# A two-layer cross-attention and expert kernel: a first exponential, a product copied by halves, and a product moved in the order

### Which function is being tuned?

```python
# B = 128 sequences of 64 tokens, 128 features; 8 heads of 64 dimensions
scale = HEAD_DIM ** (-0.5)
q = (x @ Wq).reshape(B, N, NUM_HEADS, HEAD_DIM).transpose(0, 2, 1, 3)
k = (context @ Wk).reshape(B, M, NUM_HEADS, HEAD_DIM).transpose(0, 2, 1, 3)
v = (context @ Wv).reshape(B, M, NUM_HEADS, HEAD_DIM).transpose(0, 2, 1, 3)
attn = jax.nn.softmax(jnp.einsum('bhnd,bhmd->bhnm', q, k) * scale, axis=-1)
out = jnp.einsum('bhnm,bhmd->bhnd', attn, v)
out = out.transpose(0, 2, 1, 3).reshape(B, N, INNER)
return out @ Wo + bo
...
x = x + _L0_xattn_ref(_layernorm(x, axis=-1), ctx_1024, ...)
x = x + _L0_ffn_ref(_layernorm(x, axis=-1), ...)      # 16 experts, 4 chosen
x = x + _L1_xattn_ref(_layernorm(x, axis=-1), ctx_1024, ctx_1024, ...)
x = x + _L1_ffn_ref(_layernorm(x, axis=-1), ...)      # 8 experts, 2 chosen
```

### What does the change do?

Before its first step ScalarE applies one exponential to a one-element column that GpSimd has set to zero. The eight products of combine are issued half by half instead of pair by pair, and each half raises its own signal; ScalarE and VectorE take A_hi and A_lo in two pieces of 128x512 instead of one of 128x1024. k0 0 waits for the first piece of A_lo and k0 1 for the second. Combine 1 comes after k0 1 in the order. The counts of the later waits on the same semaphores are raised to fit (prep_a 3 to 4 and 4 to 5, prep_v 2 to 3), and those lines are left out.

```diff
 def first_keys(t):
 
-    steps = [("ctx_split", 0), ("combine", 0), ("combine", 1)] if t == 0 else []
-    steps += [("ln_stats", 1), ("k0", 0), ("k0", 1), ("ln_apply", 1)]
+    steps = [("ctx_split", 0), ("combine", 0)] if t == 0 else []
+    steps += [("ln_stats", 1), ("k0", 0), ("k0", 1)]
+    steps += [("combine", 1)] if t == 0 else []
+    steps += [("ln_apply", 1)]
...
                     src = (pt if j else ex)[:, 0, :].rearrange("p (a n) -> p a n", a=2)
-                    for i in range(H0 // 2):
-                        cols = slice(P * i, P * i + P)
-                        for half in range(2):
-                            dims = slice(DH0 * half, DH0 * half + DH0)
+                    for half in range(2):
+                        dims = slice(DH0 * half, DH0 * half + DH0)
+                        for i in range(H0 // 2):
+                            cols = slice(P * i, P * i + P)
                             mm = pe.matmul(BANK[2 * j + half][:, cols], src[dims, 0, cols], src[dims, 1, cols],
                                            start=True, stop=True, skip_group_check=True)
-                    mm.then_inc(prep_products, 1)
+                        mm.then_inc(prep_products, 1)
                 elif name == "k0":
 
                     if j == 0:
                         pe.wait_ge(ctx_split_ready[t], 1)
-                        if t == 0:
-                            pe.wait_ge(prep_v, 1)
+                    if t == 0 and j < 2:
+                        pe.wait_ge(prep_v, j + 1)
...
                         if t == 0:
-                            pe.wait_ge(prep_a, 2)
+                            pe.wait_ge(prep_a, 3)
...
+            act.wait_ge(first_set, 1)
+            act.activation(first_exp[:, :], first_exp[:, :], ACT.Exp)
+
...
-                    act.wait_ge(prep_products, 1)
-                    act.activation(A_hi[:, :, :], ps01[:, :, :].rearrange("p a (b d) -> p (a b) d", d=D), ACT.Copy,
-                                   scale=DH0 ** -0.5).then_inc(prep_a, 1)
+                    for half in range(2):
+                        act.wait_ge(prep_products, half + 1)
+                        act.activation(A_hi[:, H0 // 2 * half:H0 // 2 * half + H0 // 2, :],
+                                       BANK[half].rearrange("p (b d) -> p b d", d=D), ACT.Copy,
+                                       scale=DH0 ** -0.5).then_inc(prep_a, 1)
                 elif name == "combine":
-                    act.wait_ge(prep_products, 2)
+                    act.wait_ge(prep_products, 4)
...
                 if name == "combine" and j == 0:
-                    dve.wait_ge(prep_a, 1)
-                    dve.scalar_tensor_tensor(out=A_lo[:, :, :],
-                                             in0=ps01[:, :, :].rearrange("p a (b d) -> p (a b) d", d=D),
-                                             scalar=DH0 ** -0.5, in1=A_hi[:, :, :].bitcast(F32), op0=ALU.mult,
-                                             op1=ALU.subtract).then_inc(prep_v, 1)
+                    for half in range(2):
+                        heads = slice(H0 // 2 * half, H0 // 2 * half + H0 // 2)
+                        dve.wait_ge(prep_a, half + 1)
+                        dve.scalar_tensor_tensor(out=A_lo[:, heads, :], in0=BANK[half].rearrange("p (b d) -> p b d", d=D),
+                                                 scalar=DH0 ** -0.5, in1=A_hi[:, heads, :].bitcast(F32), op0=ALU.mult,
+                                                 op1=ALU.subtract).then_inc(prep_v, 1)
...
         def _(pool):
+            pool.memset(first_exp[:, :], 0.0).then_inc(first_set, 1)
             pool.memset(ident[:, :], 0.0)
```

More of the change, by code:

```diff
@@ L280, in build_program @@
         minus_half = sb("minus_half", [P, 2, SUBS])
+        first_exp = sb("first_exp", [P, 1])
         band = sb("band", [P, HB])
@@ L353, in build_program @@
         consts = sem("consts")
+        first_set = sem("first_set")
         prep_products = sem("prep_products")
@@ L563, in _ @@
                     if t == 0 and j == 0:
-                        pe.wait_ge(prep_a, 3)
+                        pe.wait_ge(prep_a, 4)
                     for s in range(SUBS):
@@ L572, in _ @@
                     if t == 0 and j == 0:
-                        pe.wait_ge(prep_v, 2)
+                        pe.wait_ge(prep_v, 3)
                     for n in range(ROWS // 2):
@@ L648, in _ @@
                     if t == 0 and j == 0:
-                        pe.wait_ge(prep_a, 4)
+                        pe.wait_ge(prep_a, 5)
                     for s in range(SUBS):
```

### What does the profiler show before the change?

One profiled execution on the slowest core, in us unless ns is written; L12 is line 12 of the kernel. 1 busy time (PEld: TensorE's weight loads), 2 busy tenths in 40 slices (PEclk: granted clock), 3 DMA queues, 4 the chain that ended last, 5 costly groups with the idle time before them and its releaser, 6 DMA issues.

```text
span 295.5 us, 6265 instructions; the slowest of 8 cores (292.9 to 295.5 us)
## 1 busy us (share of the span) xinstructions
PE 262.9 (89%) x1960; PEld 204.5 (69%) x1960; DVE 208.8 (71%) x577; ACT 172.1 (58%) x422; POOL 77.3 (26%) x70
## 2 busy tenths in 40 slices
PE   0798795998999949887999699999999999999995
PEld 0642373545688736656888487777889899999994
DVE  0445775788787888899979877888645867555554
ACT  0665958979866663777766945568524334334330
POOL 1116036485576553523355330000000100000000
PEclk9999999999999985999999999999999999999999
DMA  6999300000000000000000000000000000000001
GB/s 143 296 330 306 133 0 2 0 1 3 1 0 2 1 3 0 1 2 0 2 2 2 2 0 3 0 0 3 2 0 2 1 10 28 0 2 3 1 0 38
DMA packets 2080, 9.81 MB, mean 33 GB/s; under 512 B 240, under 2 KB 384, under 8 KB 1536
## 3 DMA queue, kind: packets, MB, share of 16 engines
q1 hardware_dynamic: 2048, 9.41, 10.3%
HBM read 8.88 MB, written 0.52 MB: 32 GB/s over the span
## 4 chain that ended last, share of the span: by engine, by line
PE 72%; DVE 11%; ACT 7%; issue 6%; DMA 2%; POOL 1%; DVEq 0%; SPq 0%; ACTq 0%; POOLq 0%
PE ps L651 20%; PE ps L440 9%; PE ps L442 8%; PE ps L441 8%; PE ps L566 7%; PE ps L475 4%; DVE x L967 3%; PE ps L518 3%; PE ps L614 2%; DMA ctx_t<-ctxT 2%; PE ps L603 2%; PE ps L594 2%; PE ps L500 2%; DVE mx L774 2%; ACT kp L684 1%
## 5 line engine op out<-in xcount | busy, mean ns | idle before, releaser
L760 ACT ACTIVATE work<-ps 128x512 f32<-128x512 f32 x64 | 38.5, 603 | 62.1 <-PE ps L442 59.9
L651 PEld LDWEIGHTS ps<-w_sb,work 128*128 128x128 f32 x512 | 65.6, 191 | 7.6 <-issue 3.2
L651 PE MATMUL ps<-w_sb,work 128*128 128x128 f32 x512 | 67.4, 276 | 0.3 <-DVE x_in L986 0.3
L975 DVE SCALAR_TENSOR_TENSOR work<-work,ps 128x512 f32<-128x512 f32 x64 | 42.6, 681 | 21.5 <-ACT work L760 21.3
L1039 POOL TENSOR_TENSOR work<-work 128x512 f32<-128x512 f32 x32 | 40.9, 1277 | 43.5 <-ACT work L748 43.5
L967 DVE SCALAR_TENSOR_TENSOR x<-ps,r,x 128x128 f32<-128x128 f32 x128 | 36.0, 344 | 5.8 <-PE ps L566 4.6
L566 PEld LDWEIGHTS ps<-w,work 128*128 128x128 f32 x256 | 32.3, 192 | 9.2 <-issue 7.8
L566 PE MATMUL ps<-w,work 128*128 128x128 f32 x256 | 35.2, 280 | 2.2 <-POOL work L1039 2.2
L745 ACT ACTIVATE work<-work 128x512 f32<-128x512 f32 x32 | 20.3, 634 | 25.6 <-DVE work L954 25.6
L1013 POOL TENSOR_TENSOR rs<-vv,minus_half 128x4 f32<-128x4 f32 (+1 forms) x8 | 9.8, 1222 | 93.8 <-DVE vv L830 92.2
L954 DVE TENSOR_SCALAR work<-ps,packed 128x512 f32<-128x512 f32 x32 | 23.8, 745 | 4.7 <-PE ps L442 4.7
(11 more groups left out here) (135 smaller groups left out, 453.4 us busy)
## 6 DMA issues: line engine op xcount, KB each, us to landing
work<-w SPq DMA_DIRECT2D x1, 2048.0 KB, 17.7
w_sb<-w SPq DMA_DIRECT2D x1, 2048.0 KB, 26.2
work<-w10T SPq DMA_DIRECT2D x1, 1024.0 KB, 11.5
w<-w20T SPq DMA_DIRECT2D x1, 1024.0 KB, 20.2
ex<-qk SPq DMA_DIRECT2D x1, 512.0 KB, 5.6
ctx_t<-ctxT SPq DMA_DIRECT2D x2, 256.0 KB, 8.9
x_in<-x SPq DMA_DIRECT2D x2, 256.0 KB, 10.0
pt<-vo SPq DMA_DIRECT2D x1, 512.0 KB, 7.7
```

The source lines that it names most:

```text
L651: mm = pe.matmul(BANK[yb][:, P * s:P * s + P], s1[:, j % 4, P * s:P * s + P], w21_sb[:, j, :], start=(c == 0 and s == 0), stop=(c == C1 - ...
L760: act.activation(th1[:, j % 2, :], BANK[b], ACT.Tanh, scale=0.5).then_inc(th1_ready[t], 1)
L975: dve.scalar_tensor_tensor(out=s1[:, j % 4, :], in0=th1[:, j % 2, :], scalar=1.0, in1=BANK[hb], op0=ALU.add, op1=ALU.mult).then_inc(free[h ...
```

### How long did it take before?

| | kernel before |
|---|---|
| time of the profiled execution, us | 297.01 |
| its span on the slowest core, us | 295.5 |
| spans of the eight cores, us | 292.9 to 295.5 |
| TensorE matmuls busy | 262.9 us, 89% |
| VectorE busy | 208.8 us, 71% |
| ScalarE busy | 172.1 us, 58% |
| GpSimd busy | 77.3 us, 26% |
| chain that ended last, by engine | PE 72%, DVE 11%, ACT 7%, issue 6%, DMA 2% |
| TensorE busy in 0 to 6.76 / 6.76 to 12.26 / 12.26 to 17 / 17 to 26 us | 0.00 / 4.09 / 3.87 / 8.99 us |

### Did it help?

The edit cost 0.64% of the run time.

The changed kernel takes 298.63 us, the median of 9 runs (298.27 to 300.29), against 297.2 us before; the ratio is 1.0064 with a 95% interval of 1.0041 to 1.0087. It is slower, by 0.64% or 1.9 us by the ratio (the medians are 1.4 us apart).

What follows compares the result with a forecast made beforehand. The prediction took a chain of waits in the first 17 us, up to the transposes, as the bound. Statistics at 11.6 instead of 11.85 us gain about 0.25 us of 297.2, giving 297.0 us, range 295.8 to 297.9.

Steps and rivals of the forecast that it cites:

- That neighbours on the same rows can't overlap: First product of weights: with halves outermost, sixteen instructions run one after another, second half ending near 10.3 us, not 8.84.
- the price of 3.4 us for the product: First product by halves: sixteen instructions of at least 0.21 us at TensorE's slow pace, one after another, against 2.08 us before.
- the adverse case: Strongest slower way: products near 0.26 us each, statistics 0.5 us late, value product adding 0.6 us; 298.3 us; chance of slower 0.12.
- the half copy to A_hi: ScalarE's copy of one half, ahead of the statistics: half of 1.01 us, taken as 0.6 us.
- the half subtraction to A_lo: VectorE's subtraction for one half, before the statistics: the 1.25 us after the copy, halved and with its start, 0.7 us.
- So what the statistics gain, the kernel should gain, once: First 17 us: TensorE runs almost without a gap after the transposes, so the statistics' gain, about 0.25 us, passes to the kernel.
- Moving the value product keeps TensorE's work the same: Value product behind the second key projection: TensorE's work stays the same and a gap is filled; no size given.
- The gain if the overlap was kept: Products of weights: if their overlap isn't lost, the whole 1.28 us is gained and the time is 295.9 us.
- the earlier table load: ScalarE's start: the first exponential moves the 1.28 us function table load to before the data lands.

### Why was the prediction wrong?

**Main cause.** The kernel was forecast a little faster (297.0 us) and came out 0.64% slower, at 298.63 us. The cause is the loop order of the value product, in the place to which it was moved. Issued half by half, neighbours among its eight products of 64 contracted rows lie on the same half of the rows; issued in pairs, as before, they lie on opposite halves. TensorE is at its slow pace there, with 512-column matmuls 0.43 us apart where later they are 0.23 us apart. By halves the product takes 3.1 us in place of 2.08 at this pace, and on half of the cores the pace does not rise during it, so that the two key projections behind it take 2.63 us in place of 1.49. With pairs put back in the value product alone the kernel took 295.96 us, and with pairs in both products 295.74 us, 0.41% under the kernel before. Neither edit loses as much alone: the loop by halves put into the kernel before took 297.65 us (0.34% slower), and the move with pairs is a gain.

**That neighbours on the same rows can't overlap: right, but the price of 3.4 us for the product was too high.** The prediction took each of the sixteen instructions at 0.21 us and put them one after another. The 0.21 does not follow from its 0.132 us at full pace (doubled that is 0.26, which it kept for the adverse case), but it is what the trace shows between neighbours on the same half. But about 1.0 us after the first instruction the other half's instructions begin to start in between, so the two halves overlap for part of the time and the product takes 3.06 us. The second half's copy starts at 9.92 us, where the prediction had that half ready at 10.3 us; with the half copy to A_hi (0.60 us) and the half subtraction to A_lo (0.69 us) priced about right, this is why the statistics gained 0.6 us and not 0.25. The first half gained nothing from coming first: its copy starts 2.14 us after the product's start, just when with pairs both halves are ready. The Trainium skill says, in "TensorE: Matmul & The Clock Gate", Part 3 on packing small matmuls, that weight loads overlap matmuls in flight only where the row group differs, and that small products on distinct row groups run concurrently. For the matmuls this trace agrees: the second of a pair starts 0.01 to 0.04 us after the first, a neighbour on the same half 0.21 us after.

**"So what the statistics gain, the kernel should gain, once": this step failed.** The statistics did gain, more than forecast (0.6 us, 11.23 against 11.85 us), and z was ready at 16.19 us. The transposes started at 18.93 us because TensorE was still busy with the key projections ahead of them. Already in the kernel before only three of the eight cores' transposes came more than 0.3 us behind the start of the last key matmul; on the other five they came 0.23 to 0.24 us behind it, with no gap at all. The page's core, with its 0.73 us wait for z, was not typical. What set TensorE's start there was the value product's wait for its weights (10.25 us on the page's core), with the key projections behind it in the order. So with pairs everywhere and the value product in its old place the early table load and the split copy moved the median start of the transposes by nothing (16.44 us both times).

**"Moving the value product keeps TensorE's work the same": this step failed too.** The serial order was priced for the first product, and for the value product it stood only in the adverse case, at 0.6 us. Measured, it costs about 1.0 us itself, and through the pace another 1.1 us on the slow cores. That the pace might depend on the order was not thought of: the slow pace was noted for the first product and then left out of the sum. The adverse case's total, 298.3 us, lies near the measured 298.63 by luck: it adds statistics that come 0.5 us late, and they came 0.6 us early. The Trainium skill, in the same page's Part 1 on the clock gate, says that the engine starts throttled and that activity releases it. The trace agrees in so far as the first key matmuls of every core stand 0.43 us apart and later ones 0.23 us. But being busy by the profile isn't enough to tell the two orders apart: the value product by halves, busy for 3.1 us, was left behind at the slow pace on four of eight cores, and with pairs, lengthened by repeating two of its four pairs to as much as 2.93 us, on none of eight. Whether the order or the smaller amount of work in the same time does it, no run separates.

**The gain if the overlap was kept, put at 1.3 us (295.9 us): the size was right, its source wrong.** With pairs the kernel took 295.74 us. The prediction had the gain come from the earlier table load; it comes with the value product's move. With pairs the key projections start at 9.91 us with the move and at 12.30 us without it, on two cores whose weights landed at 6.22 and 6.09 us, because they no longer stand behind the wait for the value product's weights. Without the move the transposes start 1.1 us later in the median, as late as in the kernel before. That the size agrees is luck.

**A second difference, not foreseen.** Near 110 us, in the routing stage where TensorE idles, the granted clock falls to 0.5 on every core of these profiles. Here are the windows from 110 to 125 us (window, length, busy us of each engine, granted clock, DMA share, GB/s), first of the slowest core after the change:

```profile
110.00:115.00 5.00, 2.60 (x10) 2.34 (x10) 3.65 (x14) 1.11 (x2) 3.87 (x3) 0.60 0.00 0
115.00:120.00 5.00, 4.78 (x13) 2.96 (x14) 4.41 (x22) 2.41 (x5) 1.27 (x1) 0.50 0.00 0
120.00:125.00 5.00, 5.00 (x32) 3.49 (x31) 3.80 (x10) 3.15 (x7) 2.53 (x2) 0.88 0.00 0
```

and of the slowest core with pairs in the value product alone:

```profile
110.00:115.00 5.00, 4.35 (x18) 3.83 (x18) 3.77 (x17) 1.28 (x3) 2.02 (x2) 0.60 0.00 0
115.00:120.00 5.00, 4.78 (x18) 2.80 (x16) 3.99 (x14) 2.86 (x6) 2.55 (x2) 0.72 0.00 0
120.00:125.00 5.00, 4.11 (x32) 2.87 (x35) 4.89 (x13) 4.17 (x13) 2.55 (x3) 1.00 0.00 2
```

At half speed the first spent 5 x 2 x (0.40 + 0.50 + 0.12) = 10.2 us and the second 5 x 2 x (0.40 + 0.28) = 6.8 us (for each window 5 us times twice what its clock lacks to 1). From the start of the transposes to the end a core needs 277.0 to 278.0 us with the short stretch and 278.0 to 278.5 us with the long one. In the profiles of the kernels before and after and of the four variants with times, the 15 cores with the long stretch, and no others, have a mean clock of 0.983 or less. Over all their executions, 49 of 72 cores had such a clock after the change, 25 of 72 with the value product put back and halves kept, 22 of 56 with the loop by halves alone on the kernel before, and 67 of 152 before, but 1 of 40 and 2 of 56 in the two kernels with pairs in the value product in its new place. Between the slowest cores of the profiled executions by halves and with pairs in both products (297.0 and 293.4 us) 3.05 us lie at the start, where the transposes begin, and 0.6 us behind it. So at most about 1 us of the difference comes back this way.

That a late rise at the start brings the long stretch is not shown. One core after the change had its rise inside the value product and the long stretch all the same (transposes at 16.05 us), the slowest core of the kernel before, at the fast pace from 13.6 us on, had the long one too, and a core with the value product put back and halves kept was slow until 17.08 us and had the short one. No run set the one without the other.

**What stays open.** Why the same halves cost 0.34% in the value product's old place (on the kernel before) and 0.64% in the new one is shown only as far as the cores' spread goes: by halves in the new place the pace rises either inside the value product or not before 17 us, in the old place at 14 to 18 us.

### What carries over to other kernels?

Products that contract 64 rows should be issued in pairs on opposite halves of the partitions, also where a consumer would like one half first. Here the first half was ready 2.1 us after the product's start in either order, and the half-by-half order cost the second half's overlap and, while TensorE was slow, the rise of its pace. Before a gain on one wait is credited to the end, look at all cores for whether the waiting engine was free to use it: here five of eight had TensorE back to back. And look at what stands ahead in a strict order: moving one step that waits for a late transfer behind steps that are ready was the edit that gained. For a kernel on eight cores the slowest counts, so an edit that leaves some cores alone and makes others late is a loss.

### What did the runs show of the hardware?

- The profile's granted clock reads 1.00 in the first 20 us after the change, though 512-column matmuls start 0.43 us apart there (1.2 GHz), until 18.6 us on one core; the spacing of matmuls shows the pace where that column doesn't.
- Eight products of 64 rows took 2.08 us in pairs on opposite row halves and 3.06 us half by half, both at the slow pace. Half by half, neighbours on one half start 0.21 us apart, and the second half begins about 1.0 us after the first, not behind its end; the first half is done no sooner than with pairs (its copy starts 2.14 us after the product's start in both).
- The last key matmul at the slow pace starts between 11.6 and 18.6 us on the eight cores of one execution after the change, and between 10.8 and 12.2 us with pairs.
- The stretch at half clock near 110 us came in two lengths only, 6.8 and 10.2 us. Over the 48 cores of six profiles the long one came on the 15 cores where the clock fell 91.4 to 92.8 us behind the start of the transposes, the short one on the 33 where it fell 93 us or more behind it.
